# The last twelve resident weight loads each wait for the load two ahead of them

## What was changed

For resident load 39 and all later ones a second wait is added. Load `r` is issued when load `r - 2` has landed; the wait for load `r - 16` stays, and ring loads get no wait of their own, but are issued by the same engine in the same order.

```diff
         HELD = 3
+        NARROW_FROM, NARROW = RES - 12, 2
         res_in = [sem(f"res_in{r}") for r in range(IN_FLIGHT)]
...
                 if r >= IN_FLIGHT:
                     sp.wait_ge(res_in[r % IN_FLIGHT], 16 * (r // IN_FLIGHT))
+                if r >= NARROW_FROM:
+                    b = r - NARROW
+                    sp.wait_ge(res_in[b % IN_FLIGHT], 16 * (b // IN_FLIGHT + 1))
                 sp.dma_start(slots(r), ffn_w[resident[r]]).then_inc(res_in[r % IN_FLIGHT], 16)
```

## The program it belongs to

```python
x = x + xattn(layernorm(x), ctx, Wq, Wkv, Wout)      # causal attention, 16 heads
x = x + ssm(layernorm(x), nu_log, theta_log, B, C, D)  # a linear scan over 32 steps
z = layernorm(x)
# the last layer, on 4 rows a core:
thought = layer_norm(z)[:, -1, :] @ agg_w + agg_b
for _ in range(4):                                    # K_STEPS
    t = gelu(layer_norm(thought) @ d1_w + d1_b)       # 1024 -> 4096
    thought = thought + (t @ d2_w + d2_b)             # 4096 -> 1024
out = z + sigmoid(z @ gate_w + gate_b) * (thought @ bc_w + bc_b)[:, None, :]
x = x + layer_norm(out)
```

## Baseline

| | before |
|---|---|
| median of 3 runs | 281.23 us (280.4 to 281.69) |
| the profiled execution's own time | 282.92 us |
| its span, slowest core (core 6) | 280.8 us |
| spans of the 8 cores | 276.1 to 280.8 us |
| mean granted TensorE clock, core 6 | 0.894 |
| PE busy | 235.3 us (84%) |
| DVE, ACT, POOL busy | 70.3, 20.1, 22.1 us |
| HBM read | 79.90 MB a core, 286 GB/s over the span |
| DMA in the chain that ended last | 20% |

### One profiled run, no edit

The page is one execution under the profiler, slowest core; times in us unless marked ns, Lnnn a source line. Parts: engine busy times, 40 slices in busy tenths (PEclk is TensorE's granted clock), DMA queues, the critical chain, the costliest instruction groups (busy, mean ns, idle before and its releaser), DMA issues.

```text
span 280.8 us, 5565 instructions; the slowest of 8 cores (276.1 to 280.8 us)
## 1 busy us (share of the span) xinstructions
PE 235.3 (84%) x2486; PEld 124.9 (44%) x2486; DVE 70.3 (25%) x244; ACT 20.1 (7%) x38; POOL 22.1 (8%) x39
## 2 busy tenths in 40 slices
PE   6699848988955839999957766999999999999980
PEld 2699615436423212223302212248834883357840
DVE  3005671023654130200200000332033203320235
ACT  1105030000301000000000000000000000022002
POOL 7000003006000110000000000010001000120000
PEclk9898995989997788999975997999999999888885
DMA  6999999999999999999999996978878878999501
GB/s 193 319 289 351 334 318 351 338 335 338 330 334 320 329 346 320 338 331 345 327 340 310 353 327 215 283 222 242 247 235 270 250 232 254 306 326 330 202 0 75
DMA packets 20518, 80.77 MB, mean 288 GB/s; under 512 B 2680, under 2 KB 2824, under 8 KB 18448
## 3 DMA queue, kind: packets, MB, share of 16 engines
q1 hardware_dynamic: 20204, 80.43, 88.1%
q10 hardware_dynamic: 292, 0.01, 0.1%
HBM read 79.90 MB, written 0.52 MB: 286 GB/s over the span
## 4 chain that ended last, share of the span: by engine, by line
PE 61%; DMA 20%; DVE 13%; issue 2%; ACT 2%; POOL 1%; SPq 1%; DVEq 0%
PE ps L977 21%; PE ps L958 17%; DMA mem<-in_ffn_w_dram 14%; PE ps L857 6%; DMA mem<-in_theta_log_dram 5%; PE ps L939 4%; PE ps L914 3%; PE ps L871 1%; PE ps L880 1%; PE ps L828 1%; DMA mem<-in_x_dram 1%; PE ps L776 1%; PE ps L785 1%; DVE mem L606 1%; POOL mem L405 1%
## 5 line engine op out<-in xcount | busy, mean ns | idle before, releaser
L958 PE MATMUL ps<-mem 128*4 128x256 f32 (+1 forms) x1192 | 69.6, 374 | 11.6 <-DMA mem<-in_ffn_w_dram 11.6
L977 PE MATMUL ps<-mem 128*4 128x512 f32 (+1 forms) x512 | 62.9, 623 | 3.0 <-DVE mem L674 2.4
L958 PEld LDWEIGHTS ps<-mem 128*4 128x4 f32 x1192 | 44.2, 90 | 35.1 <-DMA mem<-in_ffn_w_dram 22.9
L977 PEld LDWEIGHTS ps<-mem 128*4 128x4 f32 (+1 forms) x512 | 18.2, 90 | 39.2 <-issue 37.9
L405 POOL TENSOR_TENSOR mem<-mem 128x4 f32<-128x4 f32 (+1 forms) x9 | 7.3, 813 | 198.3 <-DVE mem L661 151.0
L713 DVE STREAM_TRANSPOSE mem<-ps 128x128 f32<-128x128 f32 x12 | 3.8, 314 | 73.4 <-PE ps L958 73.1
L695 DVE STREAM_TRANSPOSE mem<-ps 128x256 f32<-128x256 f32 x16 | 7.2, 450 | 49.0 <-PE ps L977 48.8
L857 PE MATMUL ps<-mem 128*128 128x512 f32 x32 | 16.6, 683 | 0.8 <-DVE mem L609 0.8
L939 PE MATMUL ps<-mem 128*128 128x512 f32 x32 | 15.9, 618 | 0.0
L809 PE MATMUL ps<-mem 128*128 128x128 f32 x128 | 15.5, 288 | 0.0
L809 PEld LDWEIGHTS ps<-mem 128*128 128x128 f32 x128 | 15.5, 204 | 0.0
(11 more groups left out here) (152 smaller groups left out, 141.7 us busy)
## 6 DMA issues: line engine op xcount, KB each, us to landing
mem<-in_ffn_w_dram SPq DMA_DIRECT2D x103, 512.0 KB, 17.7
mem<-in_WqT_dram SPq DMA_DIRECT2D x4, 1024.0 KB, 16.1
mem<-in_WoT_dram SPq DMA_DIRECT2D x4, 1024.0 KB, 27.8
mem<-in_agg_w_dram SPq DMA_DIRECT2D x4, 1024.0 KB, 21.9
mem<-in_gate_w_dram SPq DMA_DIRECT2D x8, 512.0 KB, 14.0
mem<-in_bc_w_dram SPq DMA_DIRECT2D x8, 512.0 KB, 18.7
mem<-in_WkT_dram SPq DMA_DIRECT2D x1, 1024.0 KB, 8.3
mem<-in_WvT_dram SPq DMA_DIRECT2D x1, 1024.0 KB, 21.6
```

The source lines that it names most:

```text
L958: last = nc.tensor.matmul(out[32 * n:32 * n + NB, :], hidT[i][:, at, :], piece_of(step, h)[:, n * W4 + cols.start:n * W4 + cols.stop], sta ...
L977: last = nc.tensor.matmul(hid_bank(step, i)[32 * j:32 * j + through, :], tT[:, k, 0:through], piece_of(step, h)[:, j % 2 * H4:(j % 2 + 1) ...
```

## Forecast, written ahead of the run

The kernel was taken as bound by its loads where the change acts. Load 50 landing at 177.3 plus 2.2 us of tail put step 1 2.8 us later: 281.2 + 2.8 = 284.0 us, between 280.6 and 288.0.

## Measured

The edit cost 3.3% of the run time.

The kernel takes 290.56 us (median of 4 runs, 290.21 to 290.69) against 281.46 us before: ratio 1.0328, 95% interval 1.0298 to 1.0358. It is slower by 9.1 us.

A forecast was written before the change was run, and what follows sets the result against it.

The forecast's parts named there:

- Bound by its loads, and everything behind step 0 shifts as a whole: End of step 0: TensorE idles between blocks, 1.54 us each; all work behind is TensorE's and shifts by 2.8 us.
- Load 39 goes out when 37 has landed, near 148.6, and lands at 152.2: First held load: waits until about 148.6 us with only load 38 left under way, then lands at 152.2.
- A round of two resident loads needs 3.56 us, and rounds with a ring load are covered: Loads 39 to 50: a round needs at least a lone load's 3.56 us, where the queue gave 3.1; ring-load rounds are covered.
- a load of 4.5 us under contention: Slower case for the held loads: if a load under contention takes 4.5 us, the total is about 288 us.
- The gap in front of load 39 costs what the chain of landings shows: Start of the held loads: the chain runs from 148.6 us, with 39 landing at 152.2 and 41 at 157.
- The last three blocks come together at 172.21, and 2.2 us of tail are saved: End of step 0: blocks 61 to 63 arrive together, 4.45 us before step 1; ordered landings leave about 2.2 us.
- The short queue keeps the engines level without losing rate: 279.0 us: Rival for step 0's end: last block still lands at 172.2, 2.2 us of tail saved; chance of faster 0.16.
- The sum: Whole kernel: step 1 begins near 179.5 us, 2.8 later, so 281.2 + 2.8 = 284.0 us.

## Review

### Why the prediction was wrong

The prediction was 284.0 us (280.6 to 288.0), slower; measured were 290.56 us. The direction held, and so did the main mechanism: too few open loads slow the stream that ends step 0. The cost of a round of two loads, put at the price of one lone load and with ring loads free, did not hold.

**The main cause.** Step 0 ends when its last weight block has landed, and with only two resident loads open the 16 DMA engines run out of work between loads: from 152 to 172 us they were busy 0.72 to 0.87 of the time, before 0.95 to 1.00. The loads behind load 39, the first that waits (resident loads and the ring loads between them, which bring the streamed blocks; 15 up to load 50, the last), landed 2.05 us apart in place of 1.56 (mean of the 8 cores: from 152.05 to 182.85 us, before from 151.52 to 174.97). Step 1 started 7.7 us later on average. How far ahead the waited-for load lies sets the loss. Each load is moved in 16 shares, one by each engine; from the last share of load 38 to the start of step 1 it took 50.0 us at one ahead, 35.2 (35.6 again, on another chip) at two, 30.4 at three, 26.9 at four, against 26.7 before. It is made of two parts, shown apart: with the wait put on load 39 alone the same stretch is 29.95 us, so letting the queue run empty once, in front of load 39, costs 3.2 us, and the other eleven waits the remaining 5.2.

**Bound by its loads, and everything behind step 0 shifts as a whole.** Right but for 1.8 us: step 1 to the end took 101.9 us before and 100.1 after. Since the cores drifted apart (step 1 starts from 179.7 to 187.6 us, before from 176.1 to 177.8), the slowest core pays more than the mean: 7.3 us of span (280.83 to 288.16) against 5.9.

**Load 39 goes out when 37 has landed, near 148.6, and lands at 152.2.** Right in its result: issued at 147.95, landed at 152.05 on average. It went out 0.6 us earlier and took 4.1 us in place of 3.56, and the two cancel.

**A round of two resident loads needs 3.56 us, and rounds with a ring load are covered.** This step failed, and it carries the miss. Load 41 was forecast for 157 us and landed at 157.9, load 43 for 160.6 and landed at 163.2, load 47 for 169 and landed at 174.1, load 50 for 177.3 and landed at 182.9 (means of the 8 cores). From load 39 to load 50 the forecast had 25.1 us; it took 30.8. In the chain of the slowest core the rounds without a ring load took 3.76, 4.90 and 4.76 us, and those with one or two 7.17, 7.03 and 8.45, where the forecast chain had 3.6 to 4.8.

The price of a lone load was nearly right: with one resident load open at a time the twelve took 3.95 us on average, against the 3.56 read from the kernel's first load. What was wrong is to let a round of two loads cost no more than that, and to count a ring load as covering the rest. An estimate from this case's rows: in that kernel loads 41 and 42, with nothing else open, took 3.4 us, of which 1.56 is data at the full queue's pace, so 1.85 is latency. Latency plus data would give 5.0 us for a round of two loads, 6.5 with a ring load and 8.1 with two; the larger of a lone load's time and the data, which is the prediction's rule, 3.4, 4.7 and 6.2. Measured, as means of the 8 cores, were 4.2 to 6.0 us without a ring load (five rounds, 5.0 on average), 4.9 to 6.6 with one (four rounds, 5.9) and 5.8 and 7.3 with two (6.6). On average two loads alone thus came to latency plus data, and ring loads covered only a part of the latency. Why the single rounds differ so much is not shown. The 288 us that the prediction named for a load of 4.5 us under contention came nearer by luck: a lone load took 3.95 us, and the loss lay in the rounds.

**The gap in front of load 39 costs what the chain of landings shows.** Nothing else was counted, and it came to more: up to the start of step 1, one held load alone cost 3.2 us (29.95 against 26.73), and 2.9 when it was load 47 instead, where the gap in the landings had suggested some 2. The wait is over when the slowest engine's share of load 37 is in. In core 7 that was 148.09 us, while the first engine had finished its share of load 38, all that it had, at 145.38 and none delivered a share of load 39 before 151.41; half of the shares of load 38 were in by 146.6. The gap between the landings of 38 and 39 was only 3.4 us. The Trainium skill, DMA: Bandwidth & Descriptors, section "Why a DMA increments its semaphore by 16 and not by 1", says that the engines finish their shares independently and that only the full 16 means landed; the trace agrees, with first and last share of load 38 3.97 us apart on this core.

**The last three blocks come together at 172.21, and 2.2 us of tail are saved.** Wrong, and a misreading. The landing records of that core have blocks 61, 62 and 63 at 172.17, 173.43 and 174.70 us, in order and one load apart. Only the first had idle time in the timeline, since TensorE, at the lower clock (granted 0.50 in 172 to 174 us), was still busy with the work of the block before:

```profile
173.48 1.02 PE L958 MATMUL ps<-mem 128*4 128x128 f32 x8
...
174.75 1.28 PE L958 MATMUL ps<-mem 128*4 128x128 f32 x24
```

From the last landing to step 1 it was 1.72 us before and 1.57 after, as means of the 8 cores: there was no tail to save. By luck this hardly touched the sum, which adds 2.2 us to the forecast landing of load 50 and needed 1.6.

**The short queue keeps the engines level without losing rate: 279.0 us.** Half came true. The engines are level (first and last share of load 50 are 0.8 us apart, 3.4 before), but the rate is lost. That level engines would save time at a full rate was not tried: holding at four ahead kept the rate and gave the old time, but left the shares 2.5 us apart.

**The sum.** Of the 6.3 us between 2.8 forecast and 9.1 measured, the start of step 1 makes 4.9 (it moved by 7.7 us on average), the slowest core's excess over the mean 1.4 and the profiled execution of the kernel before, slower than its median, 1.5; 1.8 come back behind step 0. The rest, 0.3, is that this kernel's profiled execution (290.21 us) was below its median.

### What to carry to other kernels

In a stretch that ends on a stream of loads, keep enough of them issued that the bytes behind the awaited one last longer than a load's way from issue to landing. That is how the four depths tried here come out: three 512 KB loads at 1.56 us each behind it, 4.7 us with ring loads left out, were enough against 3.1 to 6.0 us for a lone load (3.95 on average); two lost 3.7 us, one lost 8.5 and none 23.3. A wait on a load's landing is free while the queue behind it is full (twelve of them cost 0.1 us); one wait that empties it cost 3 us at either of the two places tried. When a round of a shallow queue is priced, a lone load's time is too little: a round of two loads cost the latency and the data of both, 5.0 us here, where a lone one took 3.4 to 3.95. Read the landings themselves: a matmul without idle time in front may still have been released by a load.

### What the runs showed of the hardware

The 16 engines' shares of one load land far apart when the queue is deep: load 50's first and last share were 3.4 us apart in the kernel before, as a mean of the 8 cores, twice the 1.56 us between loads. One drain levels them, and they stay nearer: with load 39 alone held, load 50's shares are 1.9 us apart, fifteen loads later.

A 512 KB load without another resident load beside it, issued by SyncE with all cores running, took 3.1 to 6.0 us to land, 3.95 on average. The Trainium skill, DMA: Bandwidth & Descriptors, section "Anatomy of one DMA — SWDGE (gpsimd) path", fits 2.0 us plus the bytes over 436 GB/s to a transfer issued the other way, by GpSimd; an estimate by that page is 3.2 us. The shortest loads here, issued by SyncE, lie near it (3.13, 3.31 and 3.31 us); the longer ones do not.

The cores did not lose alike: step 1 started between 179.7 and 187.6 us. What sets a core's share of the loss, and whether the long rounds come from the other cores' traffic, was not tried.
